# Another order of the first transfers and weight splits, and a plain fp32 inner product in place of a split one, in a 16-step transformer-like kernel

## The chip, the core and the metric

One core of a Trainium2 chip. The metric is the device time of the whole program in microseconds, of which the median of some runs is given. The engines of the core are TensorE (PE, matrix products), VectorE (DVE), ScalarE (ACT), GpSimd (POOL) and SyncE (SP, which here only issues transfers); transfers can be issued from ACT as well.

## The reference

The input x has 32 sequences of 128 tokens with 512 features. Four layers follow, each added to its input:

```python
# layer 0: attention over positions, masked by the prompt type of the sequence
scores = einsum(tanh(x @ W1 + b1), v)             # W1: 512 x 128, one score a token
p = softmax(where(mask, scores, -1e30));  x = x + (p @ x) / count
# layer 1: adapter of the sequence's profile
z = relu(x @ down + bd);  y = x + z @ up + bu;  x = x + layernorm(y) * g + b
# layer 2: x = x + zX * laplace_x(x) + zY * laplace_y(x) + zR * x * (1 - x)
# layer 3: h = gelu(x @ W1 + b1), 512 -> 2048;  x = x + [h @ W2 + b2, h @ We[expert] + be]
```

## The kernel before

The sequences are worked on in 16 pairs. For a pair, layers 0 to 2 are its *front*, layer 3 is its MLP. In step p the MLP of pair p runs in 16 slices t of 128 hidden features, and the pieces of the front of pair s = p + 1 are put between the slices at places given by a table (`STEADY`). The front of pair 0 runs ahead of all, in the functions called `opening`, one for each engine. Each engine has its own list of instructions, written out by hand; semaphores order them.

**Split products.** In the MLP each operand is held as a high part, rounded to fp32r, and a low part, the difference; a product is hi*hi + lo*hi + hi*lo. ACT makes high parts (`split_weights_hi`, `split_turned`), DVE low parts (`split_w1_lo`, `split_w2_lo`, `split_turned`). Weights come in 8 groups of two slices (`load_weights`; semaphores `w_in`); slice w needs `split_weights_hi(w)`, `split_w1_lo(w)` and `split_w2_lo(w)`. Within the first step they run some slices ahead of PE (ACT 4, DVE 3).

**The attention's inner product.** It is `sc = l0_w1^T xT`, 512 features in 4 chunks, 256 tokens of a pair. `front_piece` of the PE does it at t = 0 of each step. For pair 1 it is plain fp32, 4 matmuls. For pairs 2 to 15 it is split, 12 matmuls; ACT rounds xT at the end of a step (`split_xT`), DVE subtracts (`xT_lo`), and `l0_w1` is split once, at slice 6 of step 0 (`SPLIT_L0_AT`). The tanh of the result gives `th`; `score` multiplies it by `vrep`.

**The opening.** SP issues the two halves of `l0_w1` and xT in turn, then x, the down matrices of the adapters of pair 0, weight group 0, and the rest of the adapters (`lnb`, `up`, `ub`, gain), then groups 1 to 4 with the front loads of pair 1 between them. ACT issues five small ones: the two index rows `idx` (SP waits for them to find adapters and experts), `cols` (biases, v), the prompt types `pt` and `zxyr`. DVE builds tables from them (`setup`, `setup_counts`), and masks, normalises and adds. After the scores (`scores`, DVE) come the exponentials (ACT), the normalised weights (`soft`, DVE), their transposition (PE, L994), the copy (ACT, `copy_weights`), the product with the projected input (PE, L999), pooling (L1022) and the up-projection (L1027), the layer norm on DVE (`moments`, from L799 on), the stencil, and the transposition into `x3T`. `keep_busy` gives PE matmuls whose results nobody reads. ACT's part of the opening has weight splits between these pieces:

```python
                exponentials(0)
                copy_u(0, 0, u_of[0])
                split_weights_hi(0)
                copy_u(0, 1, u_of[1])
```

The functions of the kernel, with the line numbers that the profile uses:

Of the kernel before, what the change touches and what calls it, by code (L numbers as in the profile page):

```python
# [34 lines left out]
SPLIT_L0_AT = 6  # L35
# [26 lines left out]
def build(nc, x, xT, pt, prof, zXYR, expert, l0_w1, cols_src, dw, db, uw, ub, lng, lnb,  # L62
          w1, w2, b2, we, be, out):
    with ExitStack() as ctx:
        def sb(name, shape, dt=F32):
            return ctx.enter_context(nc.sbuf_tensor(name, shape, dt))
# [11 lines left out]
        shapes = dict(w1=[P, DC, HID], w2e=[P, HC, W2C], l0_w1=[P, DC, P])  # L78
        with ExitStack() as loaded:
            w1_raw, w2e_raw, l0_w1_raw = (loaded.enter_context(nc.sbuf_tensor(f"{n}_raw", shape, F32))  # L80
                                                  for n, shape in shapes.items())
        w1_lo, w2e_lo, l0_w1_lo = (sb(f"{n}_lo", shape, F32R) for n, shape in shapes.items())
        w1_hi, w2e_hi, l0_w1_hi = (sb(f"{n}_hi", shapes[n], F32R) for n in ("w1", "w2e", "l0_w1"))
# [14 lines left out]

# [3 lines left out]
        xT_hi, xT_lo = (a[:, :].rearrange("p (c n) -> p c n", c=DC) for a in scratch)  # L102
# [98 lines left out]
        xT_hi_made, xT_lo_made = sem("xT_hi_made"), sem("xT_lo_made")  # L201
        l0_hi_made, l0_lo_made = sem("l0_hi_made"), sem("l0_lo_made")
# [18 lines left out]
        def _(sp):  # L221
# [103 lines left out]
            def opening():  # L325
                for h in range(2):
                    half_c, half_rows = slice(h * DC // 2, (h + 1) * DC // 2), slice(h * D // 2, (h + 1) * D // 2)
                    sp.dma_start(l0_w1_raw[:, half_c, :], l0_w1[half_rows, :].rearrange("(c p) n -> p c n", p=P)).then_inc(hid_in[h], 16)
                    sp.dma_start(xT_v[:, half_c, :], xT[half_rows, 0:TOK].rearrange("(c p) n -> p c n", p=P)).then_inc(hid_in[h], 16)
                load_x(0)  # L330
# [11 lines left out]
                load_norm_bias(e[0], 0, 0)  # L342
                load_up(e[0], 0, 0)
# [5 lines left out]
                load_gain(e[1], 1, 1)  # L349
                load_weights(1, es)  # L350
# [134 lines left out]
        def _(act):  # L485
# [89 lines left out]
            def split_xT(s):  # L575

                act.wait_ge(x3_made, 2 * s)
                act.wait_ge(xT_in, 16 * s)
                act.copy(xT_hi, xT_v).then_inc(xT_hi_made, 1)

            def opening():
                act.dma_start(idx[:, 0, :], prof).then_inc(idx_in, 16)
# [24 lines left out]
                split_turned(0, 1)  # L607
                split_weights_hi(3)

            def step(p, front):  # L610
                s = p + 1
                more = front and not (isinstance(s, int) and s == NPAIR - 1)
                first = isinstance(p, int) and p == 0
                for t in range(HC):
                    hidden(p, t)
                    if first and t == SPLIT_L0_AT:
                        act.copy(l0_w1_hi[:, :, :], l0_w1_raw[:, :, :]).then_inc(l0_hi_made, 1)
# [20 lines left out]
                    if first and t + 4 < HC:  # L638
                        split_weights_hi(t + 4)
# [4 lines left out]
                if front:  # L644
                    split_turned(s, 0)
                if more:
                    split_xT(s + 1)
                if front:
                    split_turned(s, 1)
# [11 lines left out]
        def _(dve):  # L661
# [189 lines left out]
            def opening():  # L851
# [7 lines left out]
                split_w1_lo(0)  # L859
                split_w2_lo(0)  # L860
# [12 lines left out]
                for j in range(2):  # L873
                    split_turned(0, j)
# [4 lines left out]
            def step(p, front):  # L879
                s = p + 1  # L880
                more = front and not (isinstance(s, int) and s == NPAIR - 1)
                first = isinstance(p, int) and p == 0
                for t in range(HC):
                    if t == 0 and not first:
                        add_residual(p - 1)
                    if first and t == SPLIT_L0_AT:
                        dve.wait_ge(l0_hi_made, 1)
                        dve.wait_ge(hid_done, 2)
                        dve.tensor_tensor(l0_w1_lo[:, :, :], l0_w1_raw[:, :, :], l0_w1_hi[:, :, :].bitcast(F32),
                                          ALU.subtract).then_inc(l0_lo_made, 1)  # L890
# [51 lines left out]
        def _(pe):  # L942
# [92 lines left out]
            def opening():  # L1035
                pe.wait_ge(warm_set, 1)
                keep_busy(warm, 10)
                for c in range(DC):
                    if c == DC // 2:
                        keep_busy(warm, 2)  # L1040
# [28 lines left out]
            def front_piece(p, t):  # L1069
                s = p + 1  # L1070
                if t == 0:
# [3 lines left out]
                    if isinstance(p, int) and p == 0:  # L1075
                        pe.wait_ge(xT_in, 16)
                        for c in range(DC):
                            last = pe.matmul(sc[:, 0, :], l0_w1_raw[:, c, :], xT_v[:, c, :], start=(c == 0),
                                             stop=(c == DC - 1))
                    else:  # L1080
                        pe.wait_ge(xT_lo_made, p)
                        pe.wait_ge(l0_lo_made, 1)
                        for c in range(DC):
                            for i, (w, v) in enumerate(((l0_w1_hi, xT_hi), (l0_w1_hi, xT_lo), (l0_w1_lo, xT_hi))):
                                last = pe.matmul(sc[:, 0, :], w[:, c, :], v[:, c, :], start=(c == 0 and i == 0),  # L1085
                                                 stop=(c == DC - 1 and i == 2))
# [98 lines left out]
```

## Time and profile before

| | |
|---|---|
| median of 3 runs | 889.74 us (889.64 to 890.98) |
| profiled execution: time | 891.44 us |
| profiled execution: span from first to last instruction | 889.4 us |
| busy: PE, DVE, ACT, POOL | 98%, 71%, 52%, 12% of the span |
| granted TensorE clock, mean | 0.998 |

Busy time is an average over stages. The rows further down take the opening, step 0 and the loop apart. A PE clock of 1.0 is 2.4 GHz, 0.5 is 1.2 GHz.

### The profile page before, as it was taken

The numbers are of one execution on the slowest core, as the hardware profiler recorded it, in microseconds if no ns is written. First come the engines' busy times: TensorE is split into PE (matmuls) and PEld (weight loads), VectorE is DVE, ScalarE is ACT, GpSimd is POOL, SyncE is SP. The second block draws the span as 40 slices with busy tenths as digits, with TensorE's granted clock in tenths as the row PEclk, the third lists the DMA queues.
The fourth block names the chain that finished last, engine by engine and source line by source line (L and its number), as shares of the span: only waits on it lengthen the run. The fifth ranks groups of instructions, "written<-read, shape, count | busy, mean of one in ns | idle before, by whom it ended". The sixth has DMA issues, their size and how long they took to land.

```text
span 889.4 us, 18877 instructions
## 1 busy us (share of the span) xinstructions
PE 871.8 (98%) x5574; PEld 786.8 (88%) x5574; DVE 627.7 (71%) x1322; ACT 465.9 (52%) x1000; POOL 105.6 (12%) x144
## 2 busy tenths in 40 slices
PE   7898999999999999999999999999999999999998
PEld 5777899999998999999999999998989999999897
DVE  4979768577686867768587786857767686776721
ACT  2476555556455454645555554464555555554432
POOL 1111100111110011100111110011110111110100
PEclk9999999999999999999999999999999999999999
DMA  8976355453635536354453734546354453633300
GB/s 247 346 210 193 100 152 152 122 153 112 187 109 140 161 114 187 100 165 142 123 143 117 195 106 137 153 123 178 102 169 136 124 154 111 199 107 102 107 1 24
DMA packets 150550, 126.74 MB, mean 143 GB/s; under 512 B 17336, under 2 KB 118328, under 8 KB 150524
## 3 DMA queue, kind: packets, MB, share of 16 engines
q1 hardware_dynamic: 150088, 126.35, 48.2%
q8 instruction: 12, 0.20, 0.1%
q10 hardware_dynamic: 436, 0.08, 0.1%
q14 instruction: 14, 0.11, 0.0%
HBM read 102.26 MB, written 8.39 MB: 124 GB/s over the span
## 4 chain that ended last, share of the span: by engine, by line
PE 93%; DVE 4%; issue 1%; SPq 1%; ACT 0%; DMA 0%; DVEq 0%; ACTq 0%
PE h_ps L956 40%; PE acc L973 39%; PE turn L988 3%; PE sc L1085 2%; PE wide L1005 1%; PE sc L999 1%; PE wide L1013 1%; PE turn L1013 1%; PE turn L1005 1%; PE wide L1017 1%; PE wide L1015 1%; PE turn L1015 1%; PE turn L1017 1%; PE sc L984 1%; DVE w2e_lo L710 0%
## 5 line engine op out<-in xcount | busy, mean ns | idle before, releaser
L506 ACT ACTIVATE h_hi<-h_ps,cols 128x256 fp32r<-128x256 f32 x192 | 91.4, 476 | 297.0 <-PE h_ps L956 297.0
L748 DVE TENSOR_TENSOR h_lo<-h_ps,h_hi 128x256 fp32r<-128x256 f32 x256 | 108.1, 422 | 179.4 <-ACT h_ps L508 177.2
L973 PE MATMUL acc<-w2e_hi,h_hi 128*128 128x512 f32 x512 | 214.1, 418 | 4.8 <-DVE h_lo L748 4.6
L973 PE MATMUL acc<-w2e_lo,h_hi 128*128 128x512 f32 x512 | 201.2, 393 | 0.0
L973 PE MATMUL acc<-w2e_hi,h_lo 128*128 128x512 f32 x512 | 200.4, 391 | 0.0
L956 PEld LDWEIGHTS h_ps<-x3T_hi,w_hi 128*128 128x128 f32 x1024 | 155.6, 189 | 20.1 <-issue 0.3
L956 PE MATMUL h_ps<-x3T_lo,w_hi 128*128 128x256 f32 x1024 | 164.4, 283 | 0.0
L956 PE MATMUL h_ps<-x3T_hi,w_lo 128*128 128x256 f32 x1024 | 164.3, 283 | 0.0
L956 PE MATMUL h_ps<-x3T_hi,w_hi 128*128 128x256 f32 x1024 | 163.1, 282 | 0.1
L508 ACT ACTIVATE h_ps<-h_ps,cols 128x256 f32<-128x256 f32 x256 | 114.7, 448 | 55.6 <-PE h_ps L956 49.2
L956 PEld LDWEIGHTS h_ps<-x3T_lo,w_hi 128*128 128x128 f32 x1024 | 141.0, 191 | 0.0
L956 PEld LDWEIGHTS h_ps<-x3T_hi,w_lo 128*128 128x128 f32 x1024 | 140.8, 191 | 0.0
L973 PEld LDWEIGHTS acc<-w2e_hi,h_lo 128*128 128x128 f32 x512 | 96.2, 188 | 22.1
L973 PEld LDWEIGHTS acc<-w2e_hi,h_hi 128*128 128x128 f32 x512 | 96.8, 189 | 19.9 <-issue 5.4
L715 DVE TENSOR_TENSOR w2e_lo<-w2e_raw,w2e_hi 128x512 fp32r<-128x512 f32 x120 | 106.2, 885 | 6.5 <-ACT w2e_hi L499 6.4
L973 PEld LDWEIGHTS acc<-w2e_lo,h_hi 128*128 128x128 f32 x512 | 97.0, 189 | 13.0 <-issue 0.5
L499 ACT CAST w2e_hi<-w2e_raw 128x512 fp32r<-128x512 f32 x120 | 74.5, 621 | 0.0
L460 POOL TENSOR_TENSOR res<-x,b_sb 128x384 f32<-128x384 f32 x32 | 33.0, 1030 | 317.3 <-DMA out_x<-res 302.9
L446 POOL TENSOR_TENSOR rstd<-vpe,half 128x1 f32<-128x1 f32 x32 | 18.4, 574 | 338.6 <-DVE vpe L807 338.6
L450 POOL TENSOR_TENSOR ya<-xt 128x510 f32<-128x510 f32 x32 | 33.2, 1036 | 84.3 <-DVE xt L817 84.3
L720 DVE TENSOR_TENSOR scratch<-xt,scratch 128x512 fp32r<-128x512 f32 x28 | 26.8, 959 | 20.4 <-ACT scratch L527 20.4
L746 DVE CAST h_hi<-h_ps 128x256 fp32r<-128x256 f32 x64 | 26.9, 420 | 13.1 <-ACT h_ps L508 13.1
(151 smaller groups left out, 1026.0 us busy)
## 6 DMA issues: line engine op xcount, KB each, us to landing
w2e_raw<-in_we SPq DMA_DIRECT2D x256, 128.0 KB, 2.3
scratch<-xt SPq DMA_DIRECT2D x60, 224.0 KB, 3.4
xt<-in_x SPq DMA_DIRECT2D x16, 512.0 KB, 3.6
out_x<-res SPq DMA_DIRECT2D x32, 256.0 KB, 2.1
dw_sb<-in_dw SPq DMA_DIRECT2D x31, 256.0 KB, 4.1
lnb_sb<-in_lnb SPq DMA_DIRECT2D x31, 256.0 KB, 4.2
uw_sb<-in_uw SPq DMA_DIRECT2D x31, 256.0 KB, 4.2
ub_sb<-in_ub SPq DMA_DIRECT2D x31, 256.0 KB, 3.8
```

What stands on the lines that cost most here:

```text
L450: pool.tensor_tensor(ya[:, j, 1:D - 1], xt[:, j, 0:D - 2], xt[:, j, 2:D], ALU.add).then_inc(nb_made, 1)
L460: pool.tensor_tensor(res[:, j, 0:SH], x3[:, j, 0:SH], b2_sb[:, :], ALU.add).then_inc(res_made, 1)
L499: act.copy(experts_of(w2e_hi, c), experts_of(w2e_raw, c)).then_inc(e_hi_made, 1)
L506: act.activation(h_hi[:, t % 2, :], h_slot(t), ACT.Gelu, bias=b1_sb[:, t:t + 1]).then_inc(hi_by_act, 1)
L508: act.activation(h_slot(t), h_slot(t), ACT.Gelu, bias=b1_sb[:, t:t + 1]).then_inc(gelu_made, 1)
L715: dve.tensor_tensor(experts_of(w2e_lo, c), experts_of(w2e_raw, c), experts_of(w2e_hi, c).bitcast(F32), ALU.subtract).then_inc(e_lo_made, 1)
L720: dve.tensor_tensor(wide_lo[j], source, wide_hi[j].bitcast(F32), ALU.subtract).then_inc(wide_lo_made[j], 1)
L746: dve.tensor_copy(h_hi[:, t % 2, :], h_slot(t)).then_inc(hi_by_dve, 1)
L748: dve.tensor_tensor(h_lo[:, t % 2, :], h_slot(t), h_hi[:, t % 2, :].bitcast(F32), ALU.subtract).then_inc(h_lo_made, 1)
L956: last = pe.matmul(h_slot(t), w[:, c, t * P:(t + 1) * P], v[:, c, :], start=(c == 0 and i == 0), stop=(c == DC - 1 and i == 2))
L973: last = pe.matmul(acc[j][:, :], v[:, t % 2, j * P:(j + 1) * P], w[:, t, cols], start=(t == 0 and i == 0), stop=(t == HC - 1 and i == 2))
L988: last = pe.matmul(dst, xT_v[:, c, j * P:(j + 1) * P], adapter(2 * s + j)[0][:, c, :], start=(c == 0), stop=(c == DC - 1))
```

## The change

The inner product is plain fp32 for every pair; the split operands of it, their semaphores and the work of ACT and DVE for them are gone. In the opening the halves of `l0_w1` are issued from ACT, ahead of the index rows; `pt` and `cols` move to SP, behind xT. x follows the down matrices, and the adapters' other loads come ahead of weight group 0. ACT copies and applies the bottleneck before it splits any weights, and makes the high part of slice 4 already in the opening. DVE makes the low parts of slice 0 behind the first transposition of x3 instead of ahead of the adapter's sums. PE has one `keep_busy` matmul in place of two between the halves of the first inner product.

```diff
@@ sync: opening
                 for h in range(2):
-                    sp.dma_start(l0_w1_raw[:, half_c, :], l0_w1[half_rows, :].rearrange("(c p) n -> p c n", p=P)).then_inc(hid_in[h], 16)
                     sp.dma_start(xT_v[:, half_c, :], xT[half_rows, 0:TOK].rearrange("(c p) n -> p c n", p=P)).then_inc(hid_in[h], 16)
-                load_x(0)
+                sp.dma_start(pt_i, pt.rearrange("a n -> (a n)").partition_broadcast(P)).then_inc(pt_in, 16)
+                sp.dma_start(cols[:, :], cols_src).then_inc(cols_in, 16)
                 sp.wait_ge(idx_in, 32)
                 e = [index(0, 0)]
                 load_down(e[0], 0, 0)
                 e.append(index(0, 1))
                 load_down(e[1], 1, 1)
-                load_shared(0)
-                for j in range(2):
-                    load_down_bias(e[j], j, j)
-                es = [index(1, j) for j in range(2)]
-                for j in range(2):
-                    load_expert(0, j, es[j], w_in[0])
+                load_x(0)
                 load_norm_bias(e[0], 0, 0)
                 load_up(e[0], 0, 0)
+                for j in range(2):
+                    load_down_bias(e[j], j, j)
...
                 load_gain(e[1], 1, 1)
+                es = [index(1, j) for j in range(2)]
+                load_weights(0, es)
                 load_weights(1, es)
@@ scalar: opening
+                for h in range(2):
+                    act.dma_start(l0_w1_raw[:, half_c, :], l0_w1[half_rows, :].rearrange("(c p) n -> p c n", p=P)).then_inc(hid_in[h], 16)
                 act.dma_start(idx[:, 0, :], prof).then_inc(idx_in, 16)
                 act.dma_start(idx[:, 1, :], expert).then_inc(idx_in, 16)
-                act.dma_start(cols[:, :], cols_src).then_inc(cols_in, 16)
-                act.dma_start(pt_i, pt.rearrange("a n -> (a n)").partition_broadcast(P)).then_inc(pt_in, 16)
...
                 exponentials(0)
-                copy_u(0, 0, u_of[0])
-                split_weights_hi(0)
-                copy_u(0, 1, u_of[1])
+                for j in range(2):
+                    copy_u(0, j, u_of[j])
                 for j in range(2):
                     copy_weights(0, j, at_of[j])
                 for j in range(2):
                     plain_bottleneck(0, j, zT_of[j])
+                split_weights_hi(0)
                 split_weights_hi(1)
...
                 split_weights_hi(3)
+                split_weights_hi(4)
@@ scalar: step
-                    if first and t == SPLIT_L0_AT:
-                        act.copy(l0_w1_hi[:, :, :], l0_w1_raw[:, :, :]).then_inc(l0_hi_made, 1)
...
-                    if first and t + 4 < HC:
+                    if first and 0 < t and t + 4 < HC:
                         split_weights_hi(t + 4)
...
-                if more:
-                    split_xT(s + 1)
@@ vector: opening
                 soft(0)
-                split_w1_lo(0)
-                split_w2_lo(0)
                 for j in range(2):
                     base(0, j)
...
-                for j in range(2):
-                    split_turned(0, j)
+                split_turned(0, 0)
+                split_w1_lo(0)
+                split_turned(0, 1)
+                split_w2_lo(0)
@@ vector: step (also gone: the subtraction for l0_w1_lo at SPLIT_L0_AT)
-                if more:
-                    dve.wait_ge(xT_hi_made, s)
-                    dve.tensor_tensor(xT_lo, xT_v, xT_hi.bitcast(F32), ALU.subtract).then_inc(xT_lo_made, 1)
@@ tensor: front_piece
-                    if isinstance(p, int) and p == 0:
-                        pe.wait_ge(xT_in, 16)
-                        for c in range(DC):
-                            last = pe.matmul(sc[:, 0, :], l0_w1_raw[:, c, :], xT_v[:, c, :], ...)
-                    else:
-                        pe.wait_ge(xT_lo_made, p)
-                        pe.wait_ge(l0_lo_made, 1)
-                        for c in range(DC):
-                            for i, (w, v) in enumerate(((l0_w1_hi, xT_hi), (l0_w1_hi, xT_lo), (l0_w1_lo, xT_hi))):
-                                last = pe.matmul(sc[:, 0, :], w[:, c, :], v[:, c, :], ...)
+                    pe.wait_ge(xT_in, 16 * s)
+                    for c in range(DC):
+                        last = pe.matmul(sc[:, 0, :], l0_w1_raw[:, c, :], xT_v[:, c, :], ...)
```

## Rows read from the trace of the kernel before

**Rows 1.** The page, busy time: us, share of the span, instructions.
```profile
PE 871.8 (98%) x5574; PEld 786.8 (88%) x5574; DVE 627.7 (71%) x1322; ACT 465.9 (52%) x1000; POOL 105.6 (12%) x144
```
**Rows 2.** Table by stretch: from:to, length, each engine's busy us, clock, DMA.
```profile
0.00:35.00 35.00, 25.60 (x127) 19.45 (x128) 23.01 (x60) 9.94 (x22) 6.12 (x20) 0.95 0.94 285
62.00:92.60 30.60, 27.53 (x166) 23.44 (x166) 29.91 (x54) 18.59 (x37) 3.55 (x4) 1.00 0.54 155
92.60:790.00 697.40, 697.40 (x4516) 635.03 (x4515) 506.28 (x1063) 375.65 (x812) 83.41 (x104) 1.00 0.48 141
```
**Rows 3.** Chain of waits: start us, us, what. Plain (L1078) and split (L1085) inner product.
```profile
37.76 1.73 PE sc L1078 x8
...
203.94 1.48 PE sc L1085 x12
```
**Rows 4.** PE in order of time: start, us, operation, idle before in brackets.
```profile
8.74 1.13 PE L1043 MATMUL sc<-xT_raw,l_w_raw 128*128 128x256 f32 x4 [1.26 <-DMA xT_raw<-in_xT]
...
11.03 1.05 PE L988 MATMUL turn<-dw_sb,xT_raw 128*128 128x128 f32 x8
...
14.08 0.30 PE L994 MATMUL small<-ident,prob 128*128 128x128 f32 x1 [1.10 <-DVE prob L783]
...
16.54 0.60 PE L999 MATMUL sc<-prob,th 128*128 128x128 f32 x2 [1.97 <-ACT prob L538]
...
36.10 0.71 PE L956 MATMUL h_ps<-x3T_hi,w_hi 128*128 128x256 f32 x4
```
**Rows 5.** DVE in order of time, opening.
```profile
5.80 0.18 DVE L680 CAST cnt<-b_sb 128x32 f32<-128x32 int32 x1 [1.21 <-DMA b_sb<-in_pt]
...
9.50 0.25 DVE L692 SCALAR_TENSOR_TENSOR cnt<-qb,b_sb,cnt 128x32 f32<-128x32 f32 x1
11.29 0.42 DVE L769 TENSOR_TENSOR prob<-sc,prob 128x256 f32<-128x256 f32 x1 [1.54 <-PE sc L984]
...
21.55 0.69 DVE L799 TENSOR_TENSOR ya<-wide,ub_sb 128x512 f32<-128x512 f32 x1 [0.17 <-PE wide L1027]
```
**Rows 6.** Transfers issued at 0 to 12 us (`ub`: 12 to 15): count, KB, us to landing.
```profile
xT_raw<-in_xT SPq DMA_DIRECT2D x2, 256.0 KB, 4.7
...
cols<-in_cols ACTq DMA_DIRECT2D x1, 9.0 KB, 2.7
b_sb<-in_pt ACTq DMA_DIRECT2D x1, 16.0 KB, 3.8
...
ub_sb<-in_ub SPq DMA_DIRECT2D x1, 256.0 KB, 4.6
```
**Rows 7.** ACT in order of time, opening.
```profile
14.92 0.62 ACT L488 CAST w_hi<-w_raw 128x512 fp32r<-128x512 f32 x1 [1.69 <-DMA w2e_raw<-in_we]
...
16.22 0.27 ACT L538 COPY prob<-small 128x128 f32<-128x128 f32 x1
```
**Rows 8.** Table by stretch, opening (the third number from the right is the clock).
```profile
13.00:16.50 3.50, 0.50 (x2) 0.28 (x2) 1.87 (x6) 1.81 (x7) 0.00 (x0) 1.00 0.82 228
16.50:18.70 2.20, 2.16 (x5) 1.12 (x6) 0.52 (x1) 0.53 (x2) 0.00 (x0) 0.56 1.06 389
18.70:20.20 1.50, 1.50 (x5) 0.98 (x4) 0.69 (x1) 0.88 (x3) 0.00 (x0) 0.50 1.05 311
```
**Rows 9.** SP's issues in order of time: issue start, us.
```profile
14.51 0.38 SPq L259 DMA_DIRECT2D ub_sb<-in_ub  x1
```
**Rows 10.** DVE in order of time, where the MLP of pair 0 starts.
```profile
35.98 0.69 DVE L848 TENSOR_TENSOR x3T_lo<-wide,x3T_hi 128x512 fp32r<-128x512 f32 x1 [0.77 <-ACT x3T_hi L573]
36.59 0.68 DVE L705 TENSOR_TENSOR w_lo<-w_raw,w_hi 128x512 fp32r<-128x512 f32 x1
37.19 0.82 DVE L710 TENSOR_TENSOR w2e_lo<-w2e_raw,w2e_hi 128x640 fp32r<-128x640 f32 x1
```
**Rows 11.** PE and DVE in order of time, step 0.
```profile
49.38 0.47 PE L973 MATMUL acc<-w2e_hi,h_hi 128*128 128x512 f32 x1 [1.51 <-DVE h_lo L748]
...
61.82 0.69 DVE L889 TENSOR_TENSOR l_w_lo<-l_w_raw,l_w_hi 128x512 fp32r<-128x512 f32 x1 [2.97 <-ACT l_w_hi L617]
```

More of the change, by code:

```diff
@@ L34 @@
 SPLIT_FROM = 2
-SPLIT_L0_AT = 6
 HI_FROM = 4
@@ L72, in sem @@
             return ctx.enter_context(nc.semaphore(name))
-        shapes = dict(w1=[P, DC, HID], w2e=[P, HC, W2C], l0_w1=[P, DC, P])
+        shapes = dict(w1=[P, DC, HID], w2e=[P, HC, W2C])
         with ExitStack() as loaded:
-            w1_raw, w2e_raw, l0_w1_raw = (loaded.enter_context(nc.sbuf_tensor(f"{n}_raw", shape, F32))
+            w1_raw, w2e_raw = (loaded.enter_context(nc.sbuf_tensor(f"{n}_raw", shape, F32))
                                                   for n, shape in shapes.items())
-        w1_lo, w2e_lo, l0_w1_lo = (sb(f"{n}_lo", shape, F32R) for n, shape in shapes.items())
-        w1_hi, w2e_hi, l0_w1_hi = (sb(f"{n}_hi", shapes[n], F32R) for n in ("w1", "w2e", "l0_w1"))
+        w1_lo, w2e_lo = (sb(f"{n}_lo", shape, F32R) for n, shape in shapes.items())
+        w1_hi, w2e_hi = (sb(f"{n}_hi", shapes[n], F32R) for n in ("w1", "w2e"))
+        l0_w1_raw = sb("l0_w1_raw", [P, DC, P])
         xT_raw = sb("xT_raw", [P, DC * TOK])
@@ L573, in split_turned @@
                 act.copy(x3T_hi[:, :, j * P:(j + 1) * P], turned[j]).then_inc(x3T_hi_made, 1)
[L575 to L579, printed above, removed]
             def opening():
+                for h in range(2):
+                    half_c, half_rows = slice(h * DC // 2, (h + 1) * DC // 2), slice(h * D // 2, (h + 1) * D // 2)
+                    act.dma_start(l0_w1_raw[:, half_c, :], l0_w1[half_rows, :].rearrange("(c p) n -> p c n", p=P)).then_inc(hid_in[h], 16)
                 act.dma_start(idx[:, 0, :], prof).then_inc(idx_in, 16)
                 act.dma_start(idx[:, 1, :], expert).then_inc(idx_in, 16)
-                act.dma_start(cols[:, :], cols_src).then_inc(cols_in, 16)
-                act.dma_start(pt_i, pt.rearrange("a n -> (a n)").partition_broadcast(P)).then_inc(pt_in, 16)
                 act.dma_start(zxyr[:, :, :].rearrange("p a n -> p (a n)"),
@@ L608, in opening @@
                 split_weights_hi(3)
+                split_weights_hi(4)
             def step(p, front):
                 s = p + 1
-                more = front and not (isinstance(s, int) and s == NPAIR - 1)
                 first = isinstance(p, int) and p == 0
@@ L643, in step @@
                             split_experts_hi(p + ahead, c)
-                if front:
-                    split_turned(s, 0)
-                if more:
-                    split_xT(s + 1)
-                if front:
-                    split_turned(s, 1)
+                for j in range(2 if front else 0):
+                    split_turned(s, j)
             opening()
@@ L880, in step @@
                 s = p + 1
-                more = front and not (isinstance(s, int) and s == NPAIR - 1)
                 first = isinstance(p, int) and p == 0
@@ L885, in step @@
                         add_residual(p - 1)
[L886 to L890, printed above, removed]
                     hidden(p, t)
@@ L1039, in opening @@
                     if c == DC // 2:
-                        keep_busy(warm, 2)
+                        keep_busy(warm, 1)
                     if c % (DC // 2) == 0:
@@ L1074, in front_piece @@
                     need(pe, side_lo_made[1], 2 * (s - SPLIT_FROM))
-                    if isinstance(p, int) and p == 0:
-                        pe.wait_ge(xT_in, 16)
-                        for c in range(DC):
-                            last = pe.matmul(sc[:, 0, :], l0_w1_raw[:, c, :], xT_v[:, c, :], start=(c == 0),
-                                             stop=(c == DC - 1))
-                    else:
-                        pe.wait_ge(xT_lo_made, p)
-                        pe.wait_ge(l0_lo_made, 1)
-                        for c in range(DC):
-                            for i, (w, v) in enumerate(((l0_w1_hi, xT_hi), (l0_w1_hi, xT_lo), (l0_w1_lo, xT_hi))):
-                                last = pe.matmul(sc[:, 0, :], w[:, c, :], v[:, c, :], start=(c == 0 and i == 0),
-                                                 stop=(c == DC - 1 and i == 2))
+                    pe.wait_ge(xT_in, 16 * s)
+                    for c in range(DC):
+                        last = pe.matmul(sc[:, 0, :], l0_w1_raw[:, c, :], xT_v[:, c, :], start=(c == 0),
+                                         stop=(c == DC - 1))
                     last.then_inc(hid_done, 1)
```

7 lines of the change are left out of this document (2 added, 5 removed).

## The prediction

> **What bounds the kernel now.** I read the page first: TensorE (PE) is busy for 98% of the span [rows 1]. Then a table by stage [rows 2]: between 92.6 and 790 us it is busy for all of the 697.4 us. There VectorE (DVE), with 506 us of work, and ScalarE (ACT), with 376 us, have room. Only two stages are bound otherwise. In the opening, 0 to 35 us, PE works 25.6 of 35 us and the granted clock is 0.95 in the mean. In step 0, from 62 to 92.6 us, DVE is busy for 29.91 of 30.6 us and PE waits 3.1 us. So an edit counts in the loop by what it does to PE, and in the opening by what it does to the chain of waits. After that I read PE, ACT and DVE in order of time through the opening, and the transfers of the first 12 us.
>
> **The inner product in plain fp32.** The split form was used for 14 of the 16 pairs (2 to 15), with 12 matmuls each. In the chain, 12 split matmuls at 203.94 us take 1.48 us, and the plain form of pair 1 (8 records for 4 matmuls) takes 1.73 us at 37.76 us [rows 3]. Both were taken at full clock, both between the same two groups of `mlp_in`. So each of 14 pairs gets 1.73 - 1.48 = 0.25 us longer on the engine that is never idle there: **+3.5 us**. The lowest bound is 0, if 1.73 were a property of the first step alone; the highest is 0.35 us a pair (4.9 us), if the entry into fp32 costs another 0.1 us where the operands differ. I take the row, since the two places are alike.
>
> What leaves with it: `split_xT` on ACT and the subtraction for `xT_lo` on DVE, about 1 us each per pair. In the loop this is worth nothing: PE does not wait [rows 2], and neither engine is near its end there. So I count 0; what covers PE is its own work.
>
> **The opening, first part: the activations' way in.** `l0_w1` goes to ACT's queue, so both halves of xT are issued 0.5 to 1 us sooner and the load of x no longer runs beside them. Before, the second half came late and PE started on it at 8.74 us, after 1.26 us of waiting [rows 4]. With the data there, PE could begin it at about 7.2 us (its warm matmuls, one fewer now, end there), and the masked scores (DVE L769, 11.29 us [rows 5]) could start 1.5 us earlier, at 9.8 us. But DVE has a chain of its own: from `cnt` at 5.80 us, which waits for the prompt types, to the last count at 9.50 + 0.25 us, 3.95 us of small instructions [rows 5]. `cols` and `pt` now stand on SP's queue behind xT. Before, they landed 2.7 and 3.8 us after their issue on ACT's queue, xT's halves 4.7 us after theirs on SP's [rows 6]. Issued at about 1.75 and 2.25 us, they land between 5.6 us (ACT's figure) and 7.0 us (xT's). I take 6.5 us for `cnt`, nearer to xT's row because they share its queue: scores at 10.45 us, **-0.85 us**, bounds -1.5 and +0.2 (with another 1 us for 128 short rows each).
>
> The Trainium skill, "DMA: Bandwidth & Descriptors", section "Queues, rings and completion order", says that SP and ACT own one ring each on the same 16 engines and that an engine takes its descriptors in ring order; by this rule, which speaks against the move, `pt` can't start before xT is through, and the sum would take its upper bound.
>
> **Second part: ACT no longer splits weights ahead of the copies.** From the scores on, the order on DVE, ACT and PE is: maximum, exponentials, normalisation, then PE transposes the weights 2.79 us after L769's start (14.08 us [rows 4]). Then ACT should copy them out. It does this at 16.22 us only, because it waited until 14.92 us for group 0 of the weights and then split them [rows 7]. PE idles for 1.97 us before L999 at 16.54 us [rows 4]. In the new order nothing stands ahead of the copies: the transpose needs 0.3 us, the copy 0.27 us [rows 7], and L999 starts 3.45 us after L769 instead of 5.25 us. That is **-1.8 us**, sure to 0.2 us as long as the exponentials' inputs set the pace.
>
> **Third part: the clock.** PE's idleness ahead of 16.54 us has a price. From 16.75 to 20.2 us the granted clock is 0.5: 2.20 us at 0.56 and 1.50 us at 0.50 [rows 8] lose 0.97 + 0.75 = 1.7 us, on a stretch that ends in DVE L799 (21.55 us [rows 5]), with PE never idle. Before the fall PE had done 0.5 us of work between 13.0 and 16.5 us [rows 8]. In the new order the projections (from 11.03 us until 13 us before [rows 4]) end near 11.7 us, the transposes come at 13.2 and L999 at 13.9 us: the same 0.5 us of work, in 2.2 us. I think it likelier than not that the clock stays at 2.4 GHz: **-1.7 us**. Bounds: -1.7, and +0.8 (the fall covers the up-projection too).
>
> So L799 begins near 17.2 us instead of 21.55 us: -4.35 us. From there to the MLP (36.10 us [rows 4]) DVE works nearly without a break, on unchanged work, so this arrives whole if the tables are there. The adapter's tables now stand ahead of weight groups 0 and 1. `ub` was issued at 14.51 us [rows 9] and took 4.6 us [rows 6]; without the 1.18 MB of group 0 ahead, and with SP starting on the adapters about 1 us later (idx waits behind `l0_w1`), I put its issue at 11 to 12.5 us and its landing near 16.5 us, just ahead of need. Group 0 lands near 20.5 us, and ACT, otherwise idle there, splits it before the reaction needs ACT.
>
> **DVE's low parts move behind the transposes.** `split_w1_lo(0)` (0.68 us) falls into the gap of 0.77 us in which DVE waited for the second half of x3T before 35.98 us [rows 10]: PE's first `mlp_in` needs it, and it ends about when ACT's high part does. Cost 0; if the gap were gone, 0.7 us. `split_w2_lo(0)` (0.82 us, some 0.75 us from start to start) now follows [rows 10] and is not hidden: DVE has no gap until `nmax` of pair 1, on which exponentials, a table load, Gelu and `h_lo` of slice 2 hang. PE already waits 1.51 us for that at 49.38 us [rows 11]; this grows by 0.75 us. `split_weights_hi(4)`, one place earlier on ACT, delays the first Gelu by 1.25 us, but there the inner product of pair 1 covers it.
>
> At slice 6 the split of `l0_w1` disappears: 0.6 us of ACT and 0.69 us of DVE, which had sat idle 2.97 us until ACT was through [rows 11]. There DVE becomes the bound of step 0, and it gets back about 0.55 us of the 0.75. Net for step 0: **+0.2 us** (bounds -0.7 and +0.8).
>
> **Sum.** +3.5 - 0.85 - 1.8 - 1.7 + 0.2 = -0.65 us. The profiled execution took 891.44 us (span 889.4 us and 2.0 us around it), so it would take 890.8 us; the median of the three runs is 889.74 us, and the same difference on it gives 889.1 us.
>
> **The rivals.**
> 1. *The clock falls all the same.* PE still idles from 11.7 to 13.2 us. Then 1.7 us of the gain are missing: +1.05 us, 890.8 us. For it: the work in the gap is as small as before. Against: the gap is 1.3 us shorter. The Trainium skill, "TensorE: Matmul & The Clock Gate", section "What's actually happening", says that activity releases the throttle, so it gives either result here.
> 2. *Tables late (slower than before).* `pt`, `cols` and idx queue behind large transfers. Each microsecond by which `pt` lands after 6.5 us moves everything. Landing at 8.5 us gives +1.35 us (891.1 us), and with a stall of 1 us for `ub` or `db` behind it the time is 892.1 us; from `pt` at about 8.9 us on it is slower than can be taken for no change. For it: transfers of short rows took the moved bytes down before. It is also the ring rule's outcome, if strong.
> 3. *The opening gives more.* `pt` lands early (scores at 9.8 us), and step 0, bound by DVE, keeps the 0.69 us and more: -0.65 and -0.9 us on top, -2.2 us, 887.5 us.
> 4. *The opening does nothing*, because group 0, now late, stalls ACT ahead of the reaction, or the adapters' loads collide: +3.7 us, 893.4 us.
> 5. *The plain form costs nothing beyond the split one in the loop*, since it needs 4 weight loads fewer: -4.15 us, 885.6 us. Against: the two durations in [rows 3].
>
> **How the numbers follow.** Forecast as summed (888.3 to 889.9 us): 0.42. Rival 1: 0.18. Rival 2: 0.15. Rival 3: 0.16. Rival 4: 0.05. Rival 5: 0.04. Leaving out rivals 4 and 5 and the ends of 2 and 3, the range is 887.0 to 892.4 us. A change within 0.2% (1.8 us) can't be told from none. Faster by more comes from rivals 3 (most of it), 5 and the forecast's lower edge: 0.24. Slower by more comes from rival 4, a good part of 2 and the edge of 1: 0.16. The rest, 0.60, is within.
>
> **What would show it.** Right: the inner product's line has 8 records a pair and 1.7 us in the chain of waits; DVE L769's counterpart near 10.5 us; the pooling's first matmul near 14 us at a granted clock of 1.0; first `mlp_in` near 32 us; a PE wait for `h_lo` at slice 2 of about 2.3 us; the loop still without waits. Wrong: a stretch at 0.5 clock after 13 us, waits of DVE for `pt` beyond 7 us or of an adapter table in the opening, or a pair in the loop that doesn't get 0.25 us longer.

## The result, and the profile after

| | before | changed |
|---|---|---|
| median | 890.5 us (889.64 to 891.49, 6 runs) | 893.31 us (892.96 to 895.03, 6 runs) |
| profiled execution: time, span | 891.44, 889.4 us | 892.96, 890.9 us |

The ratio is 1.0029, 95% interval 1.0018 to 1.0041: the changed kernel is slower by 0.29%. That is 2.8 us between the medians. It lies outside the range of 887.0 to 892.4 us. The two profiled executions differ by 1.5 us, and those can be taken apart. The one of the kernel before took as long as the slowest of its six, the one of the changed kernel is the fastest of its six, so these two traces don't hold the other 1.3 us.

First the page of the changed kernel, busy times, and its table by stretch, cut at the first `mlp_in` (from:to, length, busy us of PE, PEld, DVE, ACT, POOL, then clock and DMA).

```profile
PE 873.6 (98%) x5516; PEld 786.1 (88%) x5516; DVE 617.3 (69%) x1307; ACT 454.3 (51%) x985; POOL 105.1 (12%) x144
```
```profile
0.00:32.37 32.37, 25.29 (x133) 19.62 (x133) 22.07 (x60) 10.79 (x24) 6.14 (x20) 0.95 0.85 272
...
61.00:91.50 30.50, 27.41 (x165) 23.33 (x164) 28.87 (x51) 18.16 (x36) 3.55 (x4) 1.00 0.55 156
93.00:790.00 697.00, 697.00 (x4444) 632.36 (x4443) 494.39 (x1046) 362.43 (x795) 83.64 (x104) 1.00 0.49 140
```

PE has 1.8 us more work than in [rows 1], DVE and ACT 10 and 12 us less. The loop still has no PE wait, as in [rows 2]. Next the chain of waits of the changed kernel: the inner products of pairs 2, 3, 4 and 5 and the first `acc` row of the last step. Behind it the same rows of the kernel before, then PE of the changed kernel through opening and step 0, in order of time.

```profile
96.20 1.73 PE sc L1052 x8
...
149.56 1.73 PE sc L1052 x8
...
202.92 1.73 PE sc L1052 x8
...
256.28 1.73 PE sc L1052 x8
...
844.74 1.62 PE acc L948 x6
```
```profile
97.51 1.52 PE sc L1085 x11
...
150.79 1.48 PE sc L1085 x12
...
843.23 1.62 PE acc L973 x6
```
```profile
6.19 1.03 PE L1018 MATMUL sc<-xT_raw,l_w_raw 128*128 128x256 f32 x4
...
9.30 1.16 PE L963 MATMUL turn<-dw_sb,xT_raw 128*128 128x128 f32 x8 [0.75 <-DMA dw_sb<-in_dw]
11.49 2.06 PE L963 MATMUL h_ps<-res,xT_raw 128*128 128x128 f32 x8 [1.03 <-DMA res<-in_dw]
...
14.12 0.80 PE L974 MATMUL sc<-prob,th 128*128 128x128 f32 x2
...
32.37 0.71 PE L931 MATMUL h_ps<-x3T_hi,w_hi 128*128 128x256 f32 x4
...
46.54 0.47 PE L948 MATMUL acc<-w2e_hi,h_hi 128*128 128x512 f32 x1 [2.32 <-DVE h_lo L732]
...
51.10 0.47 PE L948 MATMUL acc<-w2e_hi,h_hi 128*128 128x512 f32 x1 [1.39 <-DVE h_lo L732]
```

The period of a pair is 256.28 - 202.92 = 53.36 us; before it was 203.94 - 150.79 = 53.15 us [rows 3]. The MLP starts at 32.37 us instead of 36.10 us [rows 4]: 3.73 us are won in the opening. From there to the inner product of pair 2 it takes 96.20 - 32.37 = 63.83 us instead of 97.51 - 36.10 = 61.41 us: 2.42 us go again in step 0. From that inner product to the `acc` row of the last step it takes 748.54 us instead of 745.72 us: +2.82 us. Behind it both kernels need 46.2 us. Sum: -3.73 + 2.42 + 2.82 = +1.5 us, which is the difference of the spans.

The last row is new: a second wait, at slice 3, behind the one that [rows 11] has at slice 2. What DVE and POOL did then, in the changed kernel:

```profile
46.31 0.63 DVE L761 TENSOR_TENSOR den<-esum,cnt 128x2 f32<-128x2 f32 x1
...
47.17 1.38 DVE L767 SCALAR_TENSOR_TENSOR prob<-prob,rden,ident 128x128 f32<-128x128 f32 x2
48.48 0.94 DVE L689 TENSOR_TENSOR w_lo<-w_raw,w_hi 128x512 fp32r<-128x512 f32 x1
```
```profile
45.92 1.00 POOL L455 TENSOR_TENSOR res<-x,b_sb 128x384 f32<-128x384 f32 x1 [19.32 <-DMA b_sb<-in_b]
46.88 0.46 POOL L456 TENSOR_TENSOR res<-x,be_sb 128x128 f32<-128x128 f32 x1
47.30 1.10 POOL L455 TENSOR_TENSOR res<-x,b_sb 128x384 f32<-128x384 f32 x1
48.37 0.51 POOL L456 TENSOR_TENSOR res<-x,be_sb 128x128 f32<-128x128 f32 x1
```

And the same two engines in the kernel before, at the same slice:

```profile
49.15 0.15 DVE L777 TENSOR_TENSOR den<-esum,cnt 128x2 f32<-128x2 f32 x1
...
49.53 0.61 DVE L783 SCALAR_TENSOR_TENSOR prob<-prob,rden,ident 128x128 f32<-128x128 f32 x2
50.06 0.68 DVE L705 TENSOR_TENSOR w_lo<-w_raw,w_hi 128x512 fp32r<-128x512 f32 x1
```
```profile
44.64 1.33 POOL L460 TENSOR_TENSOR res<-x,b_sb 128x384 f32<-128x384 f32 x1 [14.32 <-DMA b_sb<-in_b]
...
47.91 0.44 POOL L461 TENSOR_TENSOR res<-x,be_sb 128x128 f32<-128x128 f32 x1
```

POOL's residual waits for a transfer, the biases `b_sb`. Before, it ran from 44.64 to 48.35 us and was over when `soft` began at 49.15 us. The transfer comes about 1.3 us later now, while DVE's work comes 2.8 us earlier, and the two meet. Three DVE rows then take 0.63, 1.38 and 0.94 us instead of 0.15, 0.61 and 0.68 us: 1.5 us more, ahead of `h_lo` of slice 3. The Trainium skill, "SBUF — State Buffer", section "Terms", says that DVE and GpSimd hold their shared port pair exclusively for a whole instruction; the trace agrees as far as these rows go, of which the first two end within 0.2 us of the end of a POOL row.

At last the clock, in the changed kernel and in the one that has only the plain product and the old opening (e2 below):

```profile
11.50:14.90 3.40, 3.26 (x13) 2.86 (x14) 1.25 (x6) 1.34 (x8) 0.00 (x0) 0.50 0.89 297
```
```profile
0.00:35.17 35.17, 24.30 (x135) 18.86 (x135) 23.34 (x61) 10.68 (x24) 6.14 (x20) 1.00 0.91 278
16.00:21.00 5.00, 4.12 (x12) 1.94 (x13) 3.11 (x5) 2.86 (x8) 0.00 (x0) 1.00 1.01 352
```

The changed kernel has its stretch of 3.4 us at 1.2 GHz too, only earlier. The other one, with the opening's instructions of [rows 8], has none and reaches the MLP at 35.17 instead of 36.10 us. So the fall in [rows 8] belonged to that execution, not to that order of work.

### The profile page after: what moved, and what is told of

Its sections match the earlier page's. It is cut to its first block, busy times and chain, and to the rows that moved or that the text cites. A ratio compares the mean times of both kernels' runs of the same rounds, so it can differ in the third digit from the quotient of the medians.

```text
span 890.9 us, 18703 instructions
## 1 busy us (share of the span) xinstructions
PE 873.6 (98%) x5516; PEld 786.1 (88%) x5516; DVE 617.3 (69%) x1307; ACT 454.3 (51%) x985; POOL 105.1 (12%) x144
## 4 chain that ended last, share of the span: by engine, by line
PE 91%; DVE 3%; ACT 1%; issue 1%; DMA 1%; SPq 1%; ACTq 0%; POOL 0%; DVEq 0%
PE h_ps L931 39%; PE acc L948 38%; PE turn L963 3%; PE sc L1052 3%; PE wide L980 1%; PE sc L974 1%; PE wide L988 1%; PE turn L988 1%; PE turn L980 1%; PE wide L992 1%; PE wide L990 1%; PE turn L990 1%; PE turn L992 1%; DMA w2e_raw<-in_we 1%; PE sc L959 1%
## 5 line engine op out<-in xcount | busy, mean ns | idle before, releaser
L931 PE MATMUL h_ps<-x3T_hi,w_hi 128*128 128x256 f32 x1024 | 165.7, 284 | 0.1
```

What stands on the lines that cost most here:

```text
L931: last = pe.matmul(h_slot(t), w[:, c, t * P:(t + 1) * P], v[:, c, :], start=(c == 0 and i == 0), stop=(c == DC - 1 and i == 2))
```

## The experiments

### The two halves of the change alone

e1 takes the hunks of the opening and keeps the split product (with the split of `l0_w1` in step 0). e2 keeps the opening of before and takes only the plain product:

```diff
+ pe.wait_ge(xT_in, 16 * s)
+ for c in range(DC): last = pe.matmul(sc[:, 0, :], l0_w1_raw[:, c, :], xT_v[:, c, :], ...)
- (waits for xT_lo_made, l0_lo_made; 3 matmuls for each c; split_xT, xT_lo, l0_w1 hi and lo)
```

> The opening's new order alone; the inner product stays split. Theory A (the loop's term is real and the rest of the loss is step 0): the MLP starts near 32.4 us as in the changed kernel, step 0 is about 2.4 us longer than before, the period of a step is 53.15 us as before, and the whole is 2.8 us faster than the changed kernel: equal to the kernel before or up to 1.3 us faster. Rival B (the plain form costs nothing on the whole, as it frees ACT and DVE): within 1 us of the changed kernel's time, about 3 us slower than before.

> The plain inner product alone; the opening as before. Theory A: period 53.36 us instead of 53.15, 13.5 times 0.21 = 2.8 us slower than before; in step 0 the missing split of l0_w1 gives back nothing, since DVE then waits for PE's next slice. Rival B (my prediction): 3.5 us slower, with 0.5 us of it given back in step 0. Rival C: no change.

e1: 890.68 us, ratio 0.9995 (0.9986 to 1.0004). Its MLP starts at 33.05 us and its step 0 takes 63.79 us. So the opening alone, some 3 us shorter, moves nothing: step 0 eats it, with the split product too. Its first wait is 1.77 us at 46.95 us; the second of the changed kernel isn't there, but the clock stood at 1.2 GHz from 47.5 to 50.9 us, which costs PE 1.7 us. Another such stretch, from 30.3 to 33.6 us, lies across the start of its MLP.

e2: 893.86 us, ratio 1.0037 (1.0024 to 1.0050), so +2.85 us; its period is 53.36 us and its step 0 61.42 us, as long as before. 14 x 0.21 = 2.9 us: the plain form is as large as the whole loss, and what ACT and DVE no longer do for it gives nothing back anywhere. e1 and e2 together, -0.3 + 2.85, account for the 2.8 us of the whole change within the uncertainty of the two ratios.

### What step 0 does with an earlier start

e3 lets POOL's first residual wait until `h_lo` of slice 4 is made (POOL then starts at 53.45 us):

```diff
+                    pool.wait_ge(h_lo_made, 5)
```

> The changed kernel, in which POOL's first residual waits until DVE has made five low parts of the hidden layer; nothing else moves. Theory A (the new PE wait of 1.39 us at slice 3 comes from POOL's residual running beside DVE's normalisation, whose two instructions take 1.38 instead of 0.61 us): that wait goes, the instructions take 0.6 us again, and the time falls by 1.3 to 1.5 us against the changed kernel. Rival B (the wait comes from DVE's backlog with the weights' low parts): the wait stays above 1 us and the time is the same.

894.20 us, ratio 1.0034 (1.0022 to 1.0045): no better than the changed kernel, where 1.3 to 1.5 us less were expected. The collision is shown, the gain isn't. DVE with POOL silent, then the table by stretch of the same kernel:

```profile
47.38 0.61 DVE L768 SCALAR_TENSOR_TENSOR prob<-prob,rden,ident 128x128 f32<-128x128 f32 x2
47.91 0.69 DVE L690 TENSOR_TENSOR w_lo<-w_raw,w_hi 128x512 fp32r<-128x512 f32 x1
```
```profile
47.70:51.10 3.40, 3.40 (x13) 2.91 (x13) 3.37 (x8) 1.30 (x3) 0.00 (x0) 0.50 1.10 348
```

The pair of operations is back at 0.61 us, and PE has no wait at slice 3. PE ran at half clock there, so that alone would prove little; but DVE gets from `den` to `h_lo` of slice 3 in 2.71 us, instead of 4.22 us in the changed kernel, without waiting for anyone in either. The wait of slice 2 remains (2.29 us at 47.22 us), a fall of the clock follows it, and this costs 1.7 us where the wait of 1.39 us had been. Step 0 takes 64.47 us, 0.6 us more than in the changed kernel.

e4 makes the low parts of slice 3 only after the scores, in the step of slice 1, and leaves POOL alone:

```diff
-                    if first and t + 3 < HC:
-                        split_w1_lo(t + 3)
-                        split_w2_lo(t + 3)
+                    if first and 0 < t and t + 3 < HC:
+                        for w in ((3, 4) if t == 1 else (t + 3,)):
+                            split_w1_lo(w)
+                            split_w2_lo(w)
```

> The changed kernel, in which DVE makes the low parts of slice 3 after the scores of pair 1 instead of before them. Theory A (the PE wait of 2.32 us at slice 2 is DVE's backlog ahead of the maximum, 0.8 us of it new): the maximum starts 1.4 us earlier, the wait falls to about 0.8 us; the residual of POOL still runs at 46 us and takes part of it back at slice 3, so the time falls by 0.5 to 1.7 us. Rival B (the table loads and Gelu of ACT set the wait): the wait stays above 2 us.

894.21 us, ratio 1.0036 (1.0022 to 1.0051), where 0.5 to 1.7 us less than the changed kernel were expected. PE and then DVE in order of time:

```profile
46.01 0.47 PE L949 MATMUL acc<-w2e_hi,h_hi 128*128 128x512 f32 x1 [0.94 <-DVE h_lo L732]
51.07 0.47 PE L949 MATMUL acc<-w2e_hi,h_hi 128*128 128x512 f32 x1 [1.89 <-DVE h_lo L732]
```
```profile
46.17 1.54 DVE L767 SCALAR_TENSOR_TENSOR prob<-prob,rden,ident 128x128 f32<-128x128 f32 x2
47.64 1.50 DVE L689 TENSOR_TENSOR w_lo<-w_raw,w_hi 128x512 fp32r<-128x512 f32 x1
49.06 1.07 DVE L694 TENSOR_TENSOR w2e_lo<-w2e_raw,w2e_hi 128x640 fp32r<-128x640 f32 x1
```

The first wait shrinks from 2.32 to 0.94 us, so it is the queue on DVE ahead of `nmax`; DVE then meets even more of POOL's work, and the second wait grows by 0.5 us. The two waits together are 0.9 us shorter, but the clock then stands near 1.2 GHz from 51.75 to 55.15 us, and step 0 takes 64.43 us.

e5 does both (POOL waits for the fourth `h_lo_made` here, that of slice 3), with the plain product; e6 the same with the split one.

> The changed kernel with both: scores of pair 1 ahead of the low parts of slice 3, and POOL's first residual after four low parts of the hidden layer. Theory (step 0 loses 2.4 us in two places, and a PE wait over 2 us there can also make the clock fall for 3.4 us): PE's wait at slice 2 is about 0.9 us, none at slice 3, no stretch at half clock after 40 us; the way from the first slice of the MLP to the inner product of pair 2 takes 60.5 to 61.5 us instead of 63.8, and the time is 890.5 to 891.5 us, as the kernel before. Rival (the waits move to later slices, as DVE bounds step 0): the way stays above 63 us, time 893 us or more.

> As the kernel with both edits, and the inner product split as before: the new opening without the plain form. Theory: its gains add up, 2.8 us under that kernel, 887.7 to 889 us, the fastest so far, some 2.5 us faster than before. Rival: step 0 is bound by DVE, and the split of l0_w1 costs 0.7 us there: 889 to 890 us.

e5: 893.81 us, ratio 1.0026 (1.0013 to 1.0038), against 890.5 to 891.5 us expected. e6: 892.04 us, ratio 1.0007 (0.9998 to 1.0016), against 887.7 to 889 us expected. The wait for DVE at slice 3 is gone, with the clock at 2.4 GHz there, and that at slice 2 is down to 0.93 us in both; but a third wait is there. PE of e6, then SP's issues in it:

```profile
53.94 1.16 PE L991 MATMUL turn<-dw_sb,xT_raw 128*128 128x128 f32 x8 [1.82 <-DMA dw_sb<-in_dw]
```
```profile
46.85 0.93 SPq L286 DMA_DIRECT2D w2e_raw<-in_we  x2
47.96 0.37 SPq L246 DMA_DIRECT2D dw_sb<-in_dw  x1
```

The down matrix for the second sequence of pair 1 is issued at 47.96 us, behind the loads of weight group 6, which fix its place in SP's queue. PE, now early, wants it at 52.1 us. In e5 the same wait is 2.27 us, and the clock is down from 55.0 to 58.7 us. Step 0 takes 64.98 us in e5 and 62.98 us in e6, whose profiled execution (889.26 us) is the fastest of its 12.

e9 has e6's edits and the split product, and issues weight group 6 two slices later, so that it stands behind that matrix:

```diff
-LATE_LOAD = {0: 5, 1: 6, 4: 7}
+LATE_LOAD = {0: 5, 3: 6, 4: 7}
```

> The kernel with both edits of step 0 and the split inner product, in which SP issues the down matrix of the second sequence of pair 1 ahead of weight group 6 instead of behind it. Theory (what the faster step 0 ran into is that matrix, which lands near 53 us whatever PE does): it lands before 50 us, PE's wait of 1.82 us for it goes, the way from the first slice of the MLP to the inner product of pair 2 falls from 63 us to about 61 us, and the time by 1.5 to 2 us. Rival (the transfers as a whole are the bound up to 55 us): another load is waited for in its place, under 0.5 us of gain.

887.54 us (887.16 to 889.44, 6 runs), ratio 0.9958 (0.9945 to 0.9971). PE of e9:

```profile
51.98 1.05 PE L991 MATMUL turn<-dw_sb,xT_raw 128*128 128x128 f32 x8
```

No wait stands there; the matrix is issued at 45.30 us. Its MLP starts at 32.19 us and step 0 takes 93.14 - 32.19 = 60.95 us, less than before the change. Only with the third wait gone does the opening's gain get through. Between the profiled executions of e6 and e9 step 0 gets 2.0 us shorter, which is what the wait explains; the medians differ by 4.5 us, and the rest isn't accounted for.

### The opening's order

e8 is the kernel before with ACT's copies ahead of the split, and nothing else:

```diff
-                copy_u(0, 0, u_of[0])
-                split_weights_hi(0)
-                copy_u(0, 1, u_of[1])
+                for j in range(2):
+                    copy_u(0, j, u_of[j])
...
+                split_weights_hi(0)
```

> The kernel before, in which only ACT's opening is reordered: both copies of u, the copies of the weights and the bottlenecks come ahead of the split of weight group 0. Theory (ACT's split ahead of the copies cost 1.8 us): the product with the projected input (16.54 us) starts near 14.8 us, the MLP 1.8 us earlier if the clock behaves alike, the adapter's tables may then be late by some tenths; the time falls by 1 to 1.8 us, less what step 0 gives back (the MLP earlier against POOL's residual). Rival: nothing, because the tables land at the old time.

890.82 us, ratio 0.9997 (0.9988 to 1.0005), where 1 to 1.8 us less were expected. PE and then DVE in it:

```profile
14.39 0.49 PE L999 MATMUL sc<-prob,th 128*128 128x128 f32 x2 [0.16 <-ACT prob L538]
19.01 1.31 PE L1027 MATMUL wide<-uw_sb,th 128*128 128x512 f32 x2 [2.19 <-DVE x L793]
```
```profile
16.90 0.69 DVE L705 TENSOR_TENSOR w_lo<-w_raw,w_hi 128x512 fp32r<-128x512 f32 x1 [3.05 <-ACT w_hi L488]
...
18.27 0.69 DVE L793 TENSOR_TENSOR x<-wide,lnb_sb 128x512 f32<-128x512 f32 x1
```

The wait of 1.97 us in [rows 4] falls to 0.16 us, so this step's mechanism is as predicted. But 2.19 us of waiting turn up at the up-projection, for DVE's sum L793. DVE's own list held that sum back: the low parts of slice 0 stand ahead of it, as in the kernel before, and they waited 3.05 us for ACT's high part, which now comes behind the copies. The sum follows them at once. Its table `lnb_sb`, issued at 12.25 us, had taken 4.2 us, so without these low parts the sum could have started near 16.5 us (an estimate from these rows). The MLP starts at 35.52 us. ACT's order and DVE's have to change together, and the tables come next.

e7 is the changed kernel with the index rows issued ahead of `l0_w1`; e10 is e9 with the same:

```diff
+                act.dma_start(idx[:, 0, :], prof).then_inc(idx_in, 16)
+                act.dma_start(idx[:, 1, :], expert).then_inc(idx_in, 16)
                 for h in range(2): (l0_w1 halves)
-                act.dma_start(idx[:, 0, :], prof).then_inc(idx_in, 16)
-                act.dma_start(idx[:, 1, :], expert).then_inc(idx_in, 16)
```

> The changed kernel with the two index rows issued on ACT ahead of the halves of l0_w1 instead of behind them. Theory (idx lands at 5.35 us because it queues behind l0_w1, this makes the down matrices late, PE idles 0.75 and 1.03 us and its clock falls in some executions): SP reads the indices near 3.5 us, the down matrices land 1.5 to 2 us earlier, PE waits for no transfer after 8 us, the MLP starts 0.3 to 1 us earlier; the time falls by at most 1 us against the changed kernel. Rival: l0_w1 then comes late and takes as much away: no change.

> As that one, with the two index rows issued ahead of l0_w1 on ACT. Theory (SP's whole list, and so the stream of weights, starts later by the landing of idx): another 0.5 to 1.5 us faster, 886 to 888 us. Rival: no further change, since PE waits for no transfer any more.

e7: 891.91 us, ratio 1.0006 (0.9998 to 1.0015), so 1.5 us under the changed kernel, although its profiled execution shows two falls of the clock, and its MLP starts at 33.23 us. That execution (893.59 us) is among its slowest. No PE wait for a down matrix is left in it, and ACT gets weight group 0 at 20.63 us instead of 22.96 us, so DVE no longer waits for the reaction behind it. e10: 887.24 us, ratio 0.9949 (0.9935 to 0.9963), not to be told from e9. Group 0 is there at 21.22 us in it. How much of e7's 1.5 us comes from the down matrices and how much from group 0 wasn't isolated.

### The changed kernel again, and PE kept busy

e11 is the changed kernel a second time. e12 is e10 with 13 matmuls of no use on PE where it idled in the opening:

```diff
+                    keep_busy(warm, (3, 4)[j])   # ahead of each projection's wait for its down matrix
+                keep_busy(warm, 6)               # ahead of the transposes
```

> The changed kernel once more, unedited, on this chip and beside these kernels: 893 to 894 us. It gives a second profile. Theory on the spread (a fall of PE's clock for 3.4 us, which costs 1.7 us on PE, comes at another place or not at all from one execution to the next, while the instructions are the same): a stretch at 0.5 stands elsewhere than at 11.5 us, or none; the MLP starts between 32.2 and 33.4 us. Rival: the clock falls at the same place each time.

> As the kernel with the index rows first and the down matrix early, with 13 more idle matmuls on PE in the opening: 3 and 4 ahead of the two projections, 6 ahead of the transposition of the weights. Theory (idle PE there makes the clock fall in some executions): no stretch at half clock between 10 and 20 us, times spread less, the median up to 1 us lower. Rival: the extra matmuls lie on the path and cost 0.5 us or more.

e11: 893.46 us (892.70 to 894.73, 12 runs), ratio 1.0022 (1.0013 to 1.0030); MLP at 32.31 us, one fall of the clock before the last step, at 46.3 to 49.7 us, and none in the opening. PE, DVE and ACT in that opening, and DVE's sum behind ACT's reaction:

```profile
13.63 0.49 PE L974 MATMUL sc<-prob,th 128*128 128x128 f32 x2 [0.16 <-ACT prob L533]
```
```profile
16.96 0.69 DVE L783 TENSOR_TENSOR ya<-wide,ub_sb 128x512 f32<-128x512 f32 x1 [0.17 <-PE wide L1002]
```
```profile
23.25 0.62 ACT L483 CAST w_hi<-w_raw 128x512 fp32r<-128x512 f32 x1 [7.52 <-DMA w2e_raw<-in_we]
```
```profile
26.39 0.69 DVE L810 TENSOR_TENSOR x<-x,xt 128x512 f32<-128x512 f32 x1 [1.57 <-ACT x L563]
```

Added up over all executions on record, the clock isn't the cause of the loss. A fall of 3.4 us lowers the mean granted clock of an execution by 0.002. Twelve executions of the kernel before have a mean of 1.000 and take 889.17 to 891.09 us; four of the changed kernel have it too and take 892.84 to 893.52 us. Nor does a fall cost its full 1.7 us in the end: of those measured beside e1 to e8, ten executions of the kernel before at 1.000 take 890.8 us in the mean, and the 17 at 0.998 take 891.2 us.

e12: 886.61 us (886.57 to 887.39, 5 runs), ratio 0.9945 (0.9932 to 0.9958). It has the lowest median and the smallest spread of all, and beats both kernels. A row of its table by stretch, for 8 to 16 us, and PE in order of time show why:

```profile
8.00:16.00 8.00, 7.75 (x54) 6.46 (x55) 4.97 (x20) 2.46 (x10) 0.00 (x0) 1.00 1.01 301
```
```profile
11.84 1.50 PE L1036 MATMUL small<-x 128*128 128x128 f32 x12
13.18 0.27 PE L997 MATMUL small<-ident,prob 128*128 128x128 f32 x1
...
13.80 0.49 PE L1002 MATMUL sc<-prob,th 128*128 128x128 f32 x2 [0.25 <-ACT prob L538]
```

PE is busy for 7.75 of 8 us, the clock doesn't fall, and the MLP starts at 31.68 us. All five executions have a mean clock of 1.000, of e10's six only its two fastest have it (886.17 and 886.43 us). So the idle matmuls bring no lower time than e10 has without a fall, but bring it each time. The medians of e10 and e12 are 0.6 us apart, and their intervals overlap; the spread (0.8 us against 2.3 us) is the clearer difference, from 5 and 6 runs.

## Why the prediction was wrong, step by step

**The step that failed: "Net for step 0: +0.2 us (bounds -0.7 and +0.8)".** It measured +2.42 us. The first half of the step was right: the wait at slice 2 grew from 1.51 to 2.32 us, where about 2.3 us was forecast, and e4 shows that it is DVE's queue. Two things were wrong with the rest. I moved the opening's gain through step 0 as if every due time moved with it; but the biases for POOL's residual, and the down matrix behind weight group 6, come when SP's queue gets to them. The first collision costs a wait of 1.39 us (e3 and e4 show that POOL's work is its cause), the second is hidden behind the first and appears in e5 and e6. Where the wait of 1.39 us is missing, in e1 and e11, a fall of the clock stands in its place, and step 0 is as long (63.79 and 63.63 us). And the 0.55 us that DVE was to get back at slice 6 never came: after the `l0_w1` split was gone, DVE waited 0.46 us for ACT at 67.67 us, and step 0 of e2, without that split, is as long (61.42 us) as that of the kernel before with it (61.41 us), with the clock at 1.0 in both. So of the 2.2 us by which the step was missed, 1.39 us are the second wait, 0.55 us the gain that didn't come, and 0.06 us the wait at slice 2; about 0.2 us stay open.

**The clock, "-1.7 us", was counted against one execution.** A fall costs PE 1.7 us of work, but it was taken for a property of the order of work. Over the profiled executions it starts near 11.5, 14, 17, 20, 30, 33, 46 to 48, 52 or 55 us, once, twice or not at all before the loop, and in the changed kernel at 11.5 us in one execution and at 46.3 us in the other (e11). The Trainium skill, "TensorE: Matmul & The Clock Gate", section "What's actually happening", says that the window in which activity is looked at is free-running; the moving place agrees with it. In the first profile the clock fell at 11.5 us, behind waits of 0.75 and 1.03 us for the down matrices. Rival 1, that the clock falls all the same, is what that profile shows, but the fall cost the opening nothing in the end: the MLP starts at 32.37 us with it and at 32.31 us without it in e11, where a wait for weight group 0 took back what the missing fall had gained (see the opening, below).

**The loop, "+3.5 us", was right in its mechanism and over by 0.6 us.** The form took 1.73 us in the chain against 1.48 us, as in [rows 3], but the period grew by 0.21 us only, 2.9 us over 14 pairs. Which neighbour gives back the 0.04 us wasn't found out.

**The opening** came to -3.73 us where -4.35 us was forecast. "-0.85 us" for the counts: the masked scores began at 10.21 us (forecast 10.45 us, before 11.29 us [rows 5]), so 1.08 us; `cols` and `pt` were there by 5.9 us, sooner than my 6.5 us. `pt` landed 3.9 us after its issue on SP's queue, against 3.8 us on ACT's before. "-1.8 us" for ACT's order: the product with the projected input (L974) began 3.91 us after the scores instead of 5.25 us, so 1.3 us. Here the exponentials' inputs didn't set the pace: the second projection ran from 11.49 us, late and at half clock, to 13.55 us, and ACT's copy of it stood ahead of the copies of the weights. In e11, without the fall, the product began 3.44 us after the scores (forecast 3.45 us). The adapter's sum stood at 17.83 us (forecast 17.2 us), 7.62 us after the scores instead of 10.26 us, which is 2.6 us for the order and the clock together instead of 3.5 us; in e11 it stood at 16.96 us. Executions without a fall in the opening compare better: 35.17 us in e2 and 32.19 us in e9, so the opening alone is worth 3.0 us, a little more than the 2.65 us forecast for its two orders (up to 0.4 us of it is chance, since the scores' product of e2 came at 10.90 us instead of 10.50 us).

The tables were in time. "Group 0 lands near 20.5 us" was wrong: ACT got it at 22.96 us and at 23.25 us in e11, and ACT's reaction stands behind its split. DVE waited 0.41 us for that reaction at 26.10 us, and 1.57 us in e11, which took back 0.8 us of the opening's gain there: from DVE's sum at 16.96 us to the MLP it is 15.35 us instead of the 14.55 us before. This is what rival 4 named, at a fraction of its size. With the index rows first (e7, e10, e12) that wait is gone, and in e12 it is 14.55 us again. The split of `w1` in the gap ahead of the second half of x3T cost nothing, as said. e8 shows that ACT's order without DVE's and the tables' brings the MLP only from 36.10 to 35.52 us, with a fall in either opening.

**The rivals and the bounds.** The time, 893.31 us, is that of rival 4 (893.4 us), but that is luck: its mechanism had the opening do nothing, while the opening gave 3.7 us and step 0 took 2.4 us of them, in the two profiled executions. My bounds of step 0 held only what DVE itself was given, and no transfer that stays where it is.

## What to carry to other kernels

When work is moved forward, list what doesn't move with it: transfers whose place in a queue is fixed, and the work on other engines that waits for them. Each is a new meeting; check whom it meets before the gain is counted, and go on to the next one behind it, since here three waits (DVE's queue, POOL's residual, the down matrix) stood one behind the other and taking away one or two of them gave nothing. With e6's edits and the third gone, e9 is 0.4% faster than the kernel before; it has the split product, and the same with the plain one wasn't run.

A stretch at the lower clock in one profiled execution is not a term of the sum. Take it out of both sides, or look at a second execution and at the mean clock of all of them first. Matmuls of no use in PE's idle time made the times steadier here.

An operation on the engine that is never idle costs its difference in the period, times the pairs, and work taken from engines with slack pays nothing for it.

## What the runs showed of the hardware

Falls of the granted clock to 1.2 GHz last about 3.4 us, cost up to 1.7 us of PE each, and come in different places in kernels that have the same instructions there. The same kernel had one at 11.5 us in one execution and at 46.3 us in another. The profiled executions of e2, e6, e9 and e12 show none before the last microseconds, although e6 has a PE wait of 1.82 us, and none followed the wait of 2.32 us in the changed kernel's first profile, while one followed 2.26 us in its second; so waits of that size don't force a fall.

DVE operations with two operands in SBUF take 2.2 to 2.5 times as long beside POOL's additions (1.50 against 0.68 us for a `w1_lo`, 1.54 against 0.61 us for the pair of `soft`), and the small `den` four times (0.63 against 0.15 us). `h_lo`, which reads PSUM and one operand in SBUF, stayed at 0.42 us at 45.97 us, beside POOL's first row.

Four plain fp32 matmuls of 256 columns take 1.73 us, twelve of the split form 1.48 us: the plain form is the slower one although it needs a third of the instructions.
